# An attention and grouped-convolution kernel: key, query and value projections moved into every chunk, one image ahead

### Which function is being tuned?

```python
# layer 0: self-attention with 128 inner channels over n = 4096 positions, per image
q = einsum('oc,bcn->bon', wq, xf) + bq[:, None]      # k and v likewise
energy = einsum('bci,bcj->bij', q, k)
attn = softmax(energy, axis=-1)
out = einsum('bcj,bij->bci', v, attn)
x = (einsum('oc,bcn->bon', wo, out) + bo[:, None]).reshape(b, c, h, w) + x
# layer 1: a 1x1 convolution in 4 groups of 128 channels, a residual and an exact GELU
y = einsum('bhwij,ijk->bhwik', xr, wc)
return gelu(x + y, approximate=False)
```

### Which lines change?

Every chunk runs the same period over all 32 chunks of the four images. Inside period g the x of chunk g + 8 (the same place in the next image) is projected to K, Q and V; the results go through staging tiles to DRAM scratch, and are loaded back into the K, Q and V tiles when those come free. The first image's K, Q and V are made in a prologue. Of four key tiles three are split and one is a float32 product. Maximum, sum and exponential work on both tiles of a pair at once (1024 columns), the exponentials go to one two-bank PSUM tile `p_ps`, and the rings of four buffers are replaced by two sets, one for even pairs and one for odd. The maximum is read from PSUM. The reciprocal is taken on four columns and broadcast; the four second-layer products stand around the end of the period.

The core of the diff (new lines and their context; removed functions are shown above):

```diff
+    q_dram = [nc.dram_tensor(f"q_{part}_scratch", [G, P, QC], fp32, kind="Internal").ap()
+              for part in ("hi", "lo")]
+    k_dram = [nc.dram_tensor(f"k_{part}_scratch", [G, P, QC], fp32, kind="Internal").ap()
+              for part in ("hi", "lo")]
...
+        stage_hi = sb("stage_hi", [P, QC], fp32r)
+        stage_lo = sb("stage_lo", [P, QC], fp32r)
...
         s_ps = bank("s_ps", [P, 2, 2, QC])
+        p_ps = bank("p_ps", [P, 2, QC])
         pv_ps = bank("pv_ps", [P, QC])
...
+        w_ps = bank("w_ps", [P, QC])
+        y_ps = [w_ps[:, :], p_ps[:, 0, :], p_ps[:, 1, :], w_ps[:, :]]
...
+        V_AT = 2
+        V_OUT_AT = 6
+        K_AT = {7: (0,), 8: (1, 2), 9: (3,)}
+        K_OUT_AT = 10
+        Q_AT = {11: (0,), 12: (1, 2), 13: (3,)}
+        Q_OUT_AT = 14
...
+            def spill_k(n):
+                sp.wait_ge(k_lo_done, n + 1)
+                sp.dma_start(k_dram[0][n], stage_hi[:, :].bitcast(fp32)).then_inc(k_spilled, 16)
+                sp.dma_start(k_dram[1][n], stage_lo[:, :].bitcast(fp32)).then_inc(k_spilled, 16)
...
+            def reload_k(n):
+                t = n % CHUNKS
+                sp.wait_ge(s_ready, PAIRS * (n - t - 1) + 2 * t + 2)
+                sp.wait_ge(k_spilled, 32 * (n - CHUNKS + 1))
+                sp.dma_start(k_hi[:, t * QC:(t + 1) * QC].bitcast(fp32), k_dram[0][n]).then_inc(k_loaded[t], 16)
+                sp.dma_start(k_lo[:, t * QC:(t + 1) * QC].bitcast(fp32), k_dram[1][n]).then_inc(k_loaded[t], 16)
...
             def values(p, g):
                 pe.wait_ge(p_lo_done, PAIRS * g + p + 1)
+                i = SPLIT * (p // 2)
+                if p % 2 == 0:
+                    split_product(pv_ps[:, :], v_lo[:, i, :], v_hi[:, i, :], even_lo[:, 0, :],
+                                  even_hi[:, 0, :], start=(p == 0), stop=False)
+                    split_product(pv_ps[:, :], v_lo[:, i + 1, :], v_hi[:, i + 1, :], even_lo[:, 1, :],
+                                  even_hi[:, 1, :], start=False, stop=False).then_inc(pv_done, 1)
+                else:
+                    split_product(pv_ps[:, :], v_lo[:, i + 2, :], v_hi[:, i + 2, :], odd_lo[:, :],
+                                  odd_hi[:, :], start=False, stop=False)
+                    pe.wait_ge(expn_done, CHUNKS * g + p // 2 + 1)
+                    pe.matmul(pv_ps[:, :], v_nat[:, p // 2, :], odd_nat[:, :], start=False,
+                              stop=(p == LAST)).then_inc(pv_done, 1)
...
+            def period(g, first=False, ahead=True, project=True, new_k=None, new_v=None):
+                n = g + CHUNKS
+                y = not first
...
+                    if ahead:
+                        if p == 0:
+                            pe.wait_ge(q_loaded, 32 * (g + 1))
+                        if p == 1:
+                            if y:
+                                pe.wait_ge(rsum_saved, g)
+                            pe.wait_ge(maxb_saved, g + 1)
+                        if p >= 2:
+                            pe.wait_ge(max_done, PAIRS * (g + 1) + p - 1)
+                        if new_k is not None and p % 2 == 0:
+                            pe.wait_ge(k_loaded[p // 2], 32 * new_k)
+                        scores(p, g + 1)
+                    if 0 < p and (p < LAST or not ahead):
+                        if p == 1 and y:
+                            pe.wait_ge(a_done, g)
+                        if new_v is not None and p % 2:
+                            pe.wait_ge(v_loaded[p // 2], 48 * new_v)
+                        values(p - 1, g)
+                    if project and V_AT <= p < V_AT + PT:
+                        if p == V_AT:
+                            for c in range(CT):
+                                pe.wait_ge(xk_loaded[c], 16 * (g + 1))
+                            pe.wait_ge(q_lo_done, n)
+                            if y:
+                                pe.wait_ge(y_saved, START + CT * (g - 1))
+                        project_v(p - V_AT, x_raw, w_ps)
+                    if project and p in K_AT:
+                        if K_AT[p][0] == 0:
+                            pe.wait_ge(v_lo_done, n + 1)
+                        for c in K_AT[p]:
+                            project_k(c, n)
+                    if project and p in Q_AT:
+                        if Q_AT[p][0] == 0:
+                            pe.wait_ge(k_lo_done, n + 1)
+                        for c in Q_AT[p]:
+                            project_q(c, n, w_ps[:, :])
+                if not ahead:
+                    values(LAST, g)
+                if y:
+                    pe.wait_ge(xy_loaded[1], 16 * g)
+                    pe.wait_ge(sums_done, PAIRS * (g + 1))
+                    layer2(1, g - 1, x_raw, y_ps[1])
+                sum_columns(g)
...
+                if y:
+                    pe.wait_ge(xy_loaded[2], 16 * g)
+                    layer2(2, g - 1, x_raw, y_ps[2])
                 if ahead:
+                    max_transpose(g + 1)
+                sum_broadcast(g)
+                if ahead:
+                    max_broadcast(g + 1)
+                if y:
+                    pe.wait_ge(xy_loaded[3], 16 * g)
+                    pe.wait_ge(y_saved, START + CT * (g - 1) + 1)
+                    layer2(3, g - 1, x_raw, y_ps[3])
+                if ahead:
+                    if new_v is not None:
+                        pe.wait_ge(v_loaded[CHUNKS - 1], 48 * new_v)
+                    values(LAST - 1, g)
                     values(LAST, g)
...
+            def exp_hi(p, g, first):
                 if p == 0:
                     act.wait_ge(first_sub_done, g + 1)
+                if not first or p >= 2:
+                    act.wait_ge(pv_done, PAIRS * g + p - 1)
+                if p == 0:
+                    act.activation(even_hi[:, 0, :], s_sb[:, 0, 0, :], ACT.Exp)
+                act.wait_ge(sub_done, PAIRS * g + p + 1)
+                if p == 0:
+                    act.activation(even_hi[:, 1, :], s_sb[:, 0, 1, :], ACT.Exp)
+                elif p % 2 == 0:
+                    act.activation(even_hi[:, :, :], s_sb[:, p, :, :], ACT.Exp)
                 else:
...
+            def exp_whole(p, g, first):
+                if first and p == 0:
+                    act.wait_ge(v_lo_done, CHUNKS)
+                    act.wait_ge(q_lo_done, CHUNKS)
+                else:
+                    act.wait_ge(sums_done, PAIRS * g + p)
+                act.activation(p_ps[:, :, :], s_sb[:, p, :, :], ACT.Exp).then_inc(exps_done, 1)
+                if p % 2:
+                    act.activation(odd_nat[:, :], s_sb[:, p, 1, :], ACT.Exp).then_inc(expn_done, 1)
...
+            def period(g, first=False, ahead=True, project=True):
+                n = g + CHUNKS
+                y = not first
+                exp_hi(0, g, first)
                 for p in range(PAIRS):
+                    exp_whole(p, g, first)
+                    if p == LAST:
+                        break
+                    if ahead:
+                        act.wait_ge(exps_done, PAIRS * g + p + 1)
+                        if p % 2:
+                            act.wait_ge(expn_done, CHUNKS * g + p // 2 + 1)
+                        save(p, g + 1)
+                    exp_hi(p + 1, g, first)
+                    if p == 0 and y:
                         split_a(g - 1)
+                    if project and V_AT <= p < V_AT + CT:
+                        c = p - V_AT
+                        act.wait_ge(xk_loaded[c], 16 * (g + 1))
+                        split_x(c, x_raw)
+                    if project and p == V_OUT_AT:
+                        act.wait_ge(q_spilled, 32 * (n - 1))
+                        if y:
+                            act.wait_ge(v_spilled, 48 * g)
...
+            def running_max(p, m):
+                dve.wait_ge(s_saved, PAIRS * m + p + 1)
+                if p == 0:
+                    dve.tensor_copy(max_sb[:, :, :], s_ps[:, 0, :, :]).then_inc(max_done, 1)
                 else:
+                    dve.wait_ge(max_done, PAIRS * m + p)
+                    dve.tensor_tensor(max_sb[:, :, :], s_ps[:, p % 2, :, :], max_sb[:, :, :], ALU.max)\
+                       .then_inc(max_done, 1)
+            def fold_max(m):
+                dve.wait_ge(max_done, PAIRS * (m + 1))
+                dve.tensor_tensor(max_sb[:, 0, :], max_sb[:, 0, :], max_sb[:, 1, :], ALU.max)\
+                   .then_inc(max_folded, 1)
...
             def rest_of_split(p, g):
                 dve.wait_ge(exps_done, PAIRS * g + p + 1)
...
+                if p % 2 == 0:
+                    dve.tensor_tensor(even_lo[:, :, :], p_ps[:, :, :], even_hi[:, :, :].bitcast(fp32),
+                                      ALU.subtract).then_inc(p_lo_done, 1)
+                else:
+                    dve.tensor_tensor(odd_lo[:, :], p_ps[:, 0, :], odd_hi[:, :].bitcast(fp32),
+                                      ALU.subtract).then_inc(p_lo_done, 1)
+            def running_sum(p, g):
+                if p == 0:
```

(64 more changed lines are left out.)

914 lines of the change are left out of this document (396 added, 518 removed).

### What did one profiled run look like?

One profiled execution on the slowest core, in us unless ns is written; L12 is line 12 of the kernel. 1 busy time (PEld: TensorE's weight loads), 2 busy tenths in 40 slices (PEclk: granted clock), 3 DMA queues, 4 the chain that ended last, 5 costly groups with the idle time before them and its releaser, 6 DMA issues.

```text
span 2268.4 us, 30578 instructions
## 1 busy us (share of the span) xinstructions
PE 2149.1 (95%) x8364; PEld 1491.6 (66%) x8364; DVE 1927.7 (85%) x2898; ACT 1696.2 (75%) x2669; POOL 1413.6 (62%) x695
## 2 busy tenths in 40 slices
PE   7999999998999999999899999999989999999996
PEld 6766666665766666666576666666667666666653
DVE  4589999998769999999867999999986889999994
ACT  3478888886567888888557788888855878888874
POOL 0077777774236777776605677777660767777764
PEclk9999999999999999999899999999989999999998
DMA  4100111113220111111322011111032101111111
GB/s 153 56 19 20 55 55 46 46 56 111 76 94 20 41 52 40 52 55 38 112 78 91 20 56 55 55 55 42 34 114 90 56 19 56 55 55 55 56 38 56
DMA packets 68065, 132.50 MB, mean 58 GB/s; under 512 B 3072, under 2 KB 4096, under 8 KB 67968
## 3 DMA queue, kind: packets, MB, share of 16 engines
q1 hardware_dynamic: 67968, 131.35, 17.3%
HBM read 97.78 MB, written 33.55 MB: 58 GB/s over the span
## 4 chain that ended last, share of the span: by engine, by line
PE 73%; POOL 13%; issue 6%; DVE 4%; ACT 3%; DMA 1%; DVEq 0%; SPq 0%; ACTq 0%; POOLq 0%
PE pv_ps L375 14%; PE s_ps L324 12%; PE s_ps L326 11%; PE s_ps L325 11%; POOL s_sb L679 9%; PE s_ps L351 5%; PE s_ps L402 4%; PE pv_ps L324 4%; PE pv_ps L325 4%; PE pv_ps L326 4%; POOL s_sb L676 3%; PE max_ps L388 2%; DVE max_ps L780 1%; ACT s_sb L546 1%; DVE xs_lo L735 1%
## 5 line engine op out<-in xcount | busy, mean ns | idle before, releaser
L679 POOL TENSOR_TENSOR s_sb<-s_sb,max_all 128x1024 f32<-128x1024 f32 x480 | 1158.2, 2443 | 0.0
L780 DVE TENSOR_TENSOR max_ps<-s_sb,max_ps 128x512 f32<-128x512 f32 x928 | 636.1, 685 | 7.9 <-ACT s_sb L546 0.6
L375 PE MATMUL pv_ps<-p_nat,v_nat 128*128 128x512 f32 x1024 | 530.2, 599 | 25.3 <-DVE rsum_all L829 23.3
L546 ACT ACTIVATE s_sb<-s_ps 128x1024 f32<-128x1024 f32 x512 | 519.6, 1015 | 28.2 <-PE s_ps L326 25.7
L324 PE MATMUL s_ps<-q_hi,k_lo 128*128 128x512 f32 x1024 | 407.9, 398 | 14.3 <-ACT s_sb L546 7.2
L324 PE MATMUL pv_ps<-p_hi,v_lo 128*128 128x512 f32 x512 | 404.9, 791 | 9.6 <-DVE p_lo L795 9.3
L326 PE MATMUL s_ps<-q_hi,k_hi 128*128 128x512 f32 x1024 | 405.5, 396 | 0.0
L325 PE MATMUL s_ps<-q_lo,k_hi 128*128 128x512 f32 x1024 | 404.3, 395 | 0.0
L795 DVE TENSOR_TENSOR p_lo<-p_ps,p_hi 128x512 fp32r<-128x512 f32 x512 | 348.7, 681 | 52.9 <-ACT p_ps L569 48.9
L560 ACT ACTIVATE p_nat<-s_sb 128x512 f32<-128x512 f32 x512 | 320.1, 625 | 93.0 <-POOL s_sb L679 85.5
L676 POOL TENSOR_TENSOR s_sb<-s_sb,max_all 128x512 f32<-128x512 f32 x64 | 80.6, 1281 | 486.1 <-ACT max_all L573 486.1
(11 more groups left out here) (75 smaller groups left out, 2674.8 us busy)
## 6 DMA issues: line engine op xcount, KB each, us to landing
x_raw<-in_x_dram SPq DMA_DIRECT2D x60, 1024.0 KB, 5.5
s_sb<-in_x_dram SPq DMA_DIRECT2D x32, 1024.0 KB, 5.6
out_dram<-x_raw SPq DMA_DIRECT2D x32, 1024.0 KB, 4.2
s_sb<-in_L_conv_wq_dram SPq DMA_DIRECT2D x1, 256.0 KB, 2.7
s_sb<-in_L_conv_wk_dram SPq DMA_DIRECT2D x1, 256.0 KB, 3.1
s_sb<-in_L_conv_wv_dram SPq DMA_DIRECT2D x1, 256.0 KB, 4.6
s_sb<-in_L_conv_wo_dram SPq DMA_DIRECT2D x1, 256.0 KB, 6.8
M_sb<-in_L_conv_wc_dram SPq DMA_DIRECT2D x1, 256.0 KB, 6.7
```

Source lines behind the costliest of these rows:

```text
L375: pe.matmul(pv_ps[:, :], v_nat[:, p, :], p_nat[:, r, :], start=(p == 0), stop=False)
L546: act.activation(s_sb[:, p, :, :], s_ps[:, p % 2, :, :], ACT.Copy).then_inc(s_saved, 1)
L679: pool.tensor_tensor(s_sb[:, p, :, :], s_sb[:, p, :, :], max_all[:, None, :].broadcast_to([P, 2, QC]), ALU.subtract)\
L780: dve.tensor_tensor(to[:, :], s_sb[:, p, h, :], before, ALU.max).then_inc(max_done, 1)
```

### How long did it take before?

| | |
|---|---|
| median of the runs | 2269.79 us |
| span of the profiled execution | 2268.4 us |
| PE (TensorE) busy | 2149.1 us (95%) |
| DVE (VectorE) busy | 1927.7 us (85%) |
| ACT (ScalarE) busy | 1696.2 us (75%) |
| POOL (GpSimd) busy | 1413.6 us (62%) |
| DMA | 132.50 MB, mean 58 GB/s |
| chain that ended last | PE 73%, POOL 13%, issue 6%, DVE 4%, ACT 3% |

### What did the forecast say?

It took the serial pair chain and the end-of-period chain, rather than TensorE, to bound the kernel. 24 x 67 = 1608, 7 x 65 = 455, prologue about 125 and end about 72 gave 2260 us, between 2180 and 2325.

### What happened to the run time?

The edit cost 3.2% of the run time.

The kernel after the change takes 2344.04 us (2342.83 to 2345.12, four runs) against 2269.76 us of the kernel before in the same runs: a ratio of 1.0325, interval 1.031 to 1.034. It is slower by 74 us, and 84 us above the predicted time.

A forecast was written before the change was run, and what follows sets the result against it.

The forecast's parts named there:

- TensorE would no longer bound: Whole period: doubted that TensorE still bounds it; by TensorE alone near 64 us for 24 chunks, 56 for the last eight.
- exponential, rest, sum and next exponential follow one another: Pair loop with one p_ps for both halves: these steps run serially, about 3.4 us a pair, 52 us for 15.
- the chain from the last pair to the next chunk's first exponential: Period's end: sum, last maximum, fold, transpose, column maximum, broadcast, copy, subtraction, two table loads, exponential; about 13 us.
- Periods with projections: 24 periods that also make K, Q and V: 66 us at best, about 67 with local stalls.
- those without: Seven periods without projection: near 65 us each, 455 us in all.
- the tail: End of the kernel, after the periods: about 72 us.
- the prologue: Start of the kernel, where the first image's K, Q and V all come first: about 125 us.
- The slower way that the prediction named: Single buffers make ScalarE, VectorE and TensorE wait at each pair: period 69.5 us, about 2320 us; chance of slower 0.42.
- TensorE's sum: TensorE's own work per period: near 64 us for 24 chunks and 56 us for the last eight.
- Parking Q, K and V in DRAM: Storing projected tiles to DRAM and reloading them: should stay hidden.
- The 1024-column operations of VectorE: VectorE's maximum and sum over 1024 columns at once: estimated 1.2 us each, from 678 ns for 512.

### Why was the prediction wrong?

**Main cause of the slowdown.** Each period of the changed kernel is one serial chain across the engines that is longer than TensorE's work: fifteen pairs through the one two-bank PSUM tile of the exponentials, 52.4 us, and the way from a chunk's last exponential to the next chunk's first, 15.9 us. Together they make 68.3 us without projections; with them it is 69.2 us, where 28 of the 31 intervals before took 59.3. The change removes 244 us of work at the image edges, but 31 longer periods cost 300 us, and prologue and tail 17 us. Of the 9.9 us more in a period with projections about 6 are, by an estimate, TensorE's own work, moved in from the edges (65.65 us busy where the chain was relieved, less 59.3); the rest are waits.

In the whole kernel the order at the end of the period was worth most: there the maximum waits behind GELU and second-layer products, and putting it first alone brought 2344.04 to 2281.81 us. The turns come second: ScalarE writes the tile, VectorE takes rest and sum out of it, and only then may ScalarE write again, so that in an even pair ScalarE waits 0.77 us and VectorE 0.59. With the same tile used as two buffers of one tile each, on top of the new order, the kernel took 2242.90 us, 1.2% below the kernel before. That the single buffer is the cause of the turns is shown by two kernels with the same instructions, without projections and with half of the odd pairs left out of the sum: 2206.53 us with one such buffer, 2014.48 us with two, and about 174 of the 192 us between them are in the pairs. With projections little of that can be had, as TensorE's work stands close behind the chain.

**The mechanism was predicted, one term was mis-sized.** The prediction held that TensorE would no longer bound, and that exponential, rest, sum and next exponential follow one another, 3.4 us a pair and 52 us for 15. Measured: 3.50 us and 52.4 us without projections, 3.57 us and 53.5 us with them. What failed is the next term, the chain from the last pair to the next chunk's first exponential, put at about 13 us: it takes 15.9 us without projections and 15.2 to 16.8 with them. The sum listed the steps of the maximum but not the work that stands ahead of them in the in-order engines. On ScalarE a table load of 1.28 us and a GELU stand ahead of the copy of the last scores; on TensorE second-layer products hold the transposes from 1918.77 to 1921.00 us. Nor did it price TensorE's clock: after 2.75 us of idle TensorE runs those products at a granted clock of 0.50, the 1.2 GHz level, and ends with such a stretch take 1.57 us longer than the same ends without one. With the order changed the chain takes 13.0 us without projections and 13.9 with them: the 13 us were those of a better order than the one that the diff has.

**How it adds up.** Periods with projections take 69.2 us instead of 67 (24 of them, 54 us), those without 68.3 instead of 65 (7, 23 us), the tail 76.8 instead of 72 (5 us), the prologue 125.9 against 125: 83 us of the 84 that the prediction missed. Errors of 2 to 3 us in one period count 31 times. The prediction's 52 and 13 us make 65; it put 66 and then 67 us with projections, without a row for the 2 us, and without these the miss would have been larger. The same margin decided the direction: at 67 and 65 us the kernel would have been 10 us faster than before. The slower way that the prediction named, a period of 69.5 us from buffers that make the engines wait at each pair, came close to the 69.2 us, but partly by luck: the pairs took 53.5 us, 1.5 more than forecast, and the end 2.2 to 3.8 us more.

**TensorE's sum was nearly right.** It was put at about 64 us with projections and 56 without (the prediction shows no working for the 56: its own steady 58.7 us, less 1 us and less the 12 query products of 2.9 us, is about 55). Where the turns were relieved, TensorE was busy for 65.65 us of a period of 67.03 with projections, and for 56.39 us of 58.71 without. An estimate from these busy times, 24 x 65.65 + 7 x 56.39 + 125.9 + 76.8 = 2173 us, is about 97 us faster than before: by it TensorE's work alone would have made the changed kernel the faster one, and the waits gave back about 170 us. No kernel with all the work reached that. It also says why single remedies gave less than expected. The chain (68.3 us) and TensorE (65.7 us) lie close together where there are projections, so a shorter chain soon meets the other limit: with half of the even pairs' rest left out, periods without projections fell by 3.2 us, but those with them by only 1.0.

**What was right.** Parking Q, K and V in DRAM is all but hidden: without stores and reloads the kernel took 2341.34 us, 3 us less. The 1024-column operations of VectorE take 1.22 us, as estimated. That TensorE would not be the limit also held: without any projections in the periods the kernel still took 2316.47 us. And VectorE's amount of work is not the limit: 17 us less of it in each period, by leaving out the running maximum of 14 pairs, left the time at 2343.71 us, since those operations stand beside the chain and not in it.

### What carries over to other kernels?

When a buffer is made twice as wide and its ring is dropped, price the whole round of write, reads and next write as one serial term, and see whether two halves of the same memory can be released one by one; that and a reordered end moved this kernel from 3% slower to 1% faster. For a chain that crosses engines at the end of a period, list for each engine what stands ahead of the chain's next step in program order, as those instructions belong to the chain; and a chain that leaves TensorE idle can also cost it its clock. A term that occurs 31 times needs to be known to a few tenths of a microsecond before its sum can say which of two kernels is faster.

### What was unexpected of the hardware?

An addition on VectorE (1024 columns) with both operands in SBUF took 3.41 us while GpSimd subtracted in SBUF and 1.21 us once GpSimd was done; with one operand in PSUM it took 1.21 us beside the same GpSimd work. GpSimd's subtraction took 2781 ns on the mean in that kernel, 2393 ns without such additions. The Trainium skill, page "SBUF — State Buffer", section "Who interferes with whom", states that a VectorE instruction with two SBUF inputs contends with a GpSimd instruction that reads SBUF, and that one with at most one SBUF input, outside the 2-port perf modes, does not; the trace agrees, with 3.41 against 1.21 us.

TensorE could fall to the 1.2 GHz level after short waits: after 2.75 us without a product the granted clock of the next 3.1 us was 0.50, and its products started 0.42 us apart instead of 0.23. So that wait cost more than its own length. It does not happen each time: of two periods with projections whose ends hold the same instructions and the same wait of TensorE, 2.25 us, one ran at a granted clock of 1.00 and took 15.27 us, the other fell to 0.50 for a while, had 0.90 on the mean and took 16.84 us.

ScalarE changes from the exponential to GELU and back once in each period but the first, and each change is a table load of 1.28 us that stood in the chain. The Trainium skill, page "ScalarE activation tables: per-element evaluation and per-set limits", section "What a function is on this engine", says that functions of different sets are one table load of 1283 ns apart; the trace agrees, with 1.28 us.

VectorE's and ScalarE's durations overlap at their ends: the sum that lasts 1.22 us is followed by the next instruction after 1.13 us, and a 1024-column ScalarE instruction of 1.03 us after 0.92. The Trainium skill, page "ScalarE: Activation LUTs", section "What ACT_TABLE_LOAD costs", says that successive activations overlap by about 93 ns; the trace is near it, with 0.11 us. So a sum of durations over successive instructions of these lengths on one engine is about a tenth too high, while a step from engine to engine costs the whole duration: an exponential of 1.02 us that starts at 1935.17 is followed by VectorE's rest at 1936.22.
